# Wider release groups on TensorE, sixteen sort buffers in four sets, a reordered sort and a one-product bias, in a graph-network and expert kernel

## The diff under test

1. The weight fold leaves the start. TensorE runs it between the two directions; the folded bias uses banks of its own, so there is one evacuation by ScalarE, behind layer norm's copies.
2. GpSimd's constants are reordered: `spread_row` (128x6400) and `iota_half` come last, with semaphores of their own. VectorE starts on the edges as soon as they are in and waits for the constants only before `position`.
3. `positions` uses eight one-hot buffers. Counting releases four buckets at a time, placing two; TensorE can place into four pairs of banks. A merge is one instruction over both banks where it was two.
4. Layer norm runs between `positions(0)` and `positions(1)`.
5. The sort has 16 buffers in four sets, released by set of four tiles. In the in pass a visit is released once, after its sort tiles; the buffer index there is computed at run time.
6. The bias of the gates: high and low parts lie in partitions 0 to 3 and 32 to 35 of one operand, so one product replaces two in `rz_products` and in `n_products`. VectorE clears that operand once, and `flags` is wider.

```diff
 # GpSimd constants
-            pool.wait_ge(S["const_step"], 5)
-            g.affine_select(out=spread_row, in_=spread_row, compare_op=ALU.not_equal, fill=float(RADIX),
...
+            g.memset(spread_row, 0.0).then_inc(S["spread_ready"], 1)
...
 # VectorE
-            v.wait_ge(S["consts"], N_CONSTS)
             v.wait_ge(S["edges_in"], 16)
...
+                if d == 0:
+                    v.wait_ge(S["consts"], N_CONSTS)
                 step(e.tensor_scalar(position, iota_cols[:, 0:NS], float(P), pad_position[:, 0:1], ALU.mult, ALU.add))
...
-                def merge(k, half, q, m):
-                    v.wait_ge(S["onehot_used"], q)
+                def merge(k, pair, m):
+                    e.copy_predicated(two(position), two(slot_step[:, onehot_at + k, 0:NS].bitcast(U16)),
+                                      pairs[pair][:, :, 0:HS]).then_inc(S["merged"], 1)
+                    v.wait_ge(S["merged"], m)
                     v.sem_inc(S["turn"], 1)
-                    for h in range(2):
-                        cols = slice(h * HS, h * HS + HS)
-                        ins = e.copy_predicated(position[:, cols], slot_step[:, k, cols].bitcast(U16),
-                                                banks[2 + 2 * half + h][:, 0:HS])
-                    ins.then_inc(S["merged"], 1)
-                    v.wait_ge(S["merged"], m)
...
             positions(0)
+            layer_norm()
             positions(1)
-            layer_norm()
...
+            with v.Fori(0, SORT_GROUPS // SETS) as r:
+                for g_ in range(SETS):
+                    v.wait_ge(S["sort_used"], r * SETS + (g_ + 1))
+                    v.sem_inc(S["turn"], 1)
+                    for i in range(GROUP):
+                        k = g_ * GROUP + i
+                        sort_step(0, r * SORT_BUFS + k, i, lambda half: row_payload[:, k, half * P:half * P + P],
+                                  slot_step[:, k, :])
...
 # TensorE
-            pe.wait_ge(S["fold_in"], 11 * 16)
...
             pe.wait_ge(S["consts"], N_CONSTS)
             for d in range(2):
                 q0 = d * 2 * NB
+                if d == 1:
+                    pe.wait_ge(S["merged"], NB + 4)
+                    fold_weights()
+                    pe.wait_ge(S["fold_done"], 1)
...
+                with pe.Fori(0, NB // 8) as r:
+                    for h_ in range(4):
+                        pe.wait_ge(S["merged"], r * 8 + (d * NB + 2 * h_ + 2))
+                        for i in (2 * h_, 2 * h_ + 1):
+                            ins = place_bucket(bass.ds(r * 8 + i, 1), i, i % 4, r * 8 + (q0 + NB + i + 1))
+                        ins.then_inc(S["onehot_used"], 1)
...
+                buf = at_ * GROUP % SORT_BUFS + i
+                return sort_products(lambda half: row_payload[:, bass.ds(buf, 1), half * P:half * P + P
+                                                              ].rearrange("p a m -> p (a m)"),
+                                     lambda h: slot_step[:, bass.ds(buf, 1), h * HS:h * HS + HS + 1
+                                                         ].rearrange("p a m -> p (a m)"))
...
-                    ins.then_inc(S["node_onehot_used"], 1)
                     if d == 0:
                         for i in range(VISIT_TILES):
-                            sort_tile(at_ * VISIT_TILES + (past + i), i, at_)
+                            ins = sort_tile(at_ * VISIT_TILES + (past + i), i, at_)
+                    ins.then_inc(S["node_onehot_used"], 1)
...
-                    t.matmul(rz_bank[:], flags_T, bias_hi[:, 0:2 * D], start=False, stop=False, skip_group_check=True)
-                    t.matmul(rz_bank[:], flags_T, bias_lo[:, 0:2 * D], start=False, stop=True, skip_group_check=True
+                    t.matmul(rz_bank[:], flags_T, bias_pack[:, 0:2 * D], start=False, stop=True, skip_group_check=True
                              ).then_inc(S["rz_summed"], 1)
```

More of the change, by code:

```diff
@@ L45 @@
 VISIT_TILES = 3
-SORT_BUFS = 4
+GROUP = 4
+SETS = 4
+SORT_BUFS = GROUP * SETS
+COUNT_GROUPS = -(-NB // GROUP)
+PLACE_GROUPS = NB // 2
+GROUPS = COUNT_GROUPS + PLACE_GROUPS
+SORT_GROUPS = SORTED_TILES // GROUP
 STEPS = NS + 4
@@ L60 @@
 NE = 6
+BIAS_ROWS = 36
 G3 = 3 * D
@@ L75 @@
 assert 2 * ITERS + (NE - 1) * REGION_COLS - 2 * (NP // (2 * P)) + 1 <= LIST_COLS
-assert MORE == NB - 3 and SORTED_TILES % SORT_BUFS == 0
+assert MORE == NB - 3 and SORT_GROUPS % SETS == 0 and NB % 4 == 2
 def gnn_moe_program(nc, x, edges, w, out, table, lists, means, routed):
@@ L86, in sem @@
             return ctx.enter_context(nc.semaphore(name))
-        banks = [ctx.enter_context(nc.psum_tensor(f"bank{i}", [P, 512], F32)) for i in range(8)]
+        pairs = [ctx.enter_context(nc.psum_tensor(f"bank{i}", [P, 2, 512], F32)) for i in range(4)]
+        banks = [pairs[i // 2][:, i % 2, :] for i in range(8)]
         iota_cols = sb("iota_cols", [P, STEPS], F16)
@@ L145, in gnn_moe_program @@
         bucket_i = sb("bucket_i", [P, 4], I32)
-        slot_step = carve("live", [SORT_BUFS, STEPS], F16)
+        carve("live", [GROUP * (STEPS // 2 + P)])
+        sort_words = (SORT_BUFS - GROUP) * (STEPS // 2 + P)
+        row_payload = over(region_at + 4 * (LIVE - sort_words), [SORT_BUFS, 2 * P], F16)
+        slot_step = over(region_at + 4 * (LIVE - sort_words + SORT_BUFS * P), [SORT_BUFS, STEPS], F16)
+        onehot_at = SORT_BUFS // 2
         iota_half = carve("live", [STEPS], F16)
@@ L169, in gnn_moe_program @@
         at["norm"] = at["sort"]
+        assert at["sort"] <= LIVE - sort_words
         ln_x = [carve("norm", [LB, D]) for _ in range(2)]
@@ L215, in gnn_moe_program @@
         gate_hi = carve("dense", [6, G3], F32R)
[L216 to L218 removed]
+        bias_pack = carve("dense", [G3 + D], F32R)[0:BIAS_ROWS, :]
+        weights = [(gate_hi, gate_lo[:], w_gate[:]), (bias_pack[0:4, :], bias_pack[32:36, :], gate_bias[:])]
         onehot_node = carve("dense", [OH, BATCH, P], F16)
@@ L531, in _ @@
                 act.dma_start(dst_, src_).then_inc(S["small_in"], 16)
[L533 to L540, removed]
             act.sem_inc(S["split_ready"], 2)
@@ L550, in _ @@
                                  ).then_inc(S["split_ready"], 1)
+            act.wait_ge(S["fold_summed"], 1)
+            for m in range(4):
+                a.copy(w_gate[:, m, 0:2 * D], banks[m][:, 0:2 * D])
+                a.copy(w_gate[:, m, 2 * D:G3], banks[4 + m // 2][:, m % 2 * D:m % 2 * D + D])
+            a.copy(gate_bias[0:2, 0:2 * D], banks[6][0:2, 0:2 * D])
+            a.copy(gate_bias[0:2, 2 * D:G3], banks[7][0:2, 0:D]).then_inc(S["fold_done"], 1)
             def hi_mean_step(q, k):
@@ L559, in _, with slot_steps @@
                 act.sem_inc(spill_landed[k], 16)
-            def slot_steps(d, t, k, u):
-                act.wait_ge(S["sort_used"], u)
-                a.activation(slot_step[:, k, :], iota_half, ACT.Sign, scale=-1.0, bias=slot_of[d][:, bass.ds(t, 1)]
+            def slot_steps(d, t, out_):
+                a.activation(out_, iota_half, ACT.Sign, scale=-1.0, bias=slot_of[d][:, bass.ds(t, 1)]
                              ).then_inc(S["column_ready"], 1)
             act.wait_ge(S["half_ready"], 2)
[L567 to L570, removed]
+            act.wait_ge(S["merged"], 2 * NB + 4)
+            act.wait_ge(S["table_stored"], NB // LB + 2)
+            with act.Fori(0, SORT_GROUPS // SETS) as r:
+                for g_ in range(SETS):
+                    act.wait_ge(S["sort_used"], r * SETS + (g_ + 1))
+                    act.sem_inc(S["turn"], 1)
+                    for k in ACT_TILES:
+                        slot_steps(0, r * SORT_BUFS + (g_ * GROUP + k), slot_step[:, g_ * GROUP + k, :])
             act.wait_ge(S["decoded"], 1)
@@ L579, in visit_step @@
             def visit_step(j, b, past):
-                t_ = (b + j) * VISIT_TILES + (past + 1)
-                slot_steps(1, t_, 1, t_ + (SORTED_TILES + 2))
+                at_ = b + j
+                act.wait_ge(S["node_onehot_used"], at_ + (OH + 1 - SETS))
+                act.sem_inc(S["turn"], 1)
+                slot_steps(1, at_ * VISIT_TILES + (past + 1),
+                           slot_step[:, bass.ds(at_ * GROUP % SORT_BUFS + 1, 1), :].rearrange("p a m -> p (a m)"))
             def bucket_steps(j, k, more, later=True):
@@ L843, in positions, with onehot @@
                 step(e.tensor_copy(pay_lo[d], s1))
+                if d == 0:
+                    v.wait_ge(S["consts"], N_CONSTS)
                 step(e.tensor_scalar(position, iota_cols[:, 0:NS], float(P), pad_position[:, 0:1], ALU.mult, ALU.add))
-                def onehot(b, k, q, number=iota_bucket):
-                    v.wait_ge(S["onehot_used"], q)
-                    e.tensor_scalar(slot_step[:, k, 0:NS], bucket, number[:, b], None, ALU.is_equal
+                def onehot(b, k, number=iota_bucket):
+                    e.tensor_scalar(slot_step[:, onehot_at + k, 0:NS], bucket, number[:, b], None, ALU.is_equal
```

(112 more changed lines are left out.)

144 lines of the change are left out of this document (78 added, 66 removed).

## What the kernel has to compute

```python
def reference(x, src, dst, ...):            # x [6250, 256], 100000 edges, dst sorted
    h = layernorm(x)
    # one convolution, run once per direction of the edges
    def conv(x, W, b, src, dst, n):
        msgs = (x @ W.T + b)[src]
        agg, cnt = segment_sum(msgs, dst, n), segment_sum(ones, dst, n)
        return agg / maximum(cnt, 1)[:, None]
    inputs = concat([conv(h, W_in, b_in, src, dst, 6250), conv(h, W_out, b_out, dst, src, 6250)])
    gi, gh = inputs @ W_ih.T + b_ih, h @ W_hh.T + b_hh        # GRU gates
    r, z = sigmoid(i_r + h_r), sigmoid(i_i + h_i)
    x = x + (1 - z) * h + z * tanh(i_n + r * h_n)
    # router, softmax, top 2 of 6 experts; each expert three 256x256 layers with relu
    return x + combined(layernorm(x))
```

## Baseline

| | before |
|---|---|
| median of 3 runs | 3282.35 us (3272.03 to 3287.7) |
| profiled execution, its own time | 3277.89 us |
| span of the profile | 3276.2 us |
| busy: PE, PEld, DVE, ACT, POOL | 76%, 46%, 66%, 26%, 71% |
| PE, DVE, POOL busy in 1000 to 1300 us (in pass) | 234.96, 225.27, 232.56 us |
| PE granted clock in the same stretch | 0.98 |
| POOL's last scatter issue starts (line 373) | 677.33 us |

### One profiled run, no edit

The page is one execution under the profiler, slowest core; times in us unless marked ns, Lnnn a source line. Parts: engine busy times, 40 slices in busy tenths (PEclk is TensorE's granted clock), DMA queues, the critical chain, the costliest instruction groups (busy, mean ns, idle before and its releaser), DMA issues. The chain is left out here.

```text
span 3276.2 us, 65985 instructions
## 1 busy us (share of the span) xinstructions
PE 2488.4 (76%) x14280; PEld 1515.5 (46%) x14281; DVE 2156.6 (66%) x7271; ACT 851.3 (26%) x1324; POOL 2313.4 (71%) x2222
## 2 busy tenths in 40 slices
PE   6461399937888777778776888888888888489895
PEld 2120255514444344334432555555555555377774
DVE  5888899847777777777775566666666766622221
ACT  0001477612222222222221111111111111144442
POOL 3077777767777777777775777777777777067785
PEclk9886699979999999999997899999999999789998
DMA  2002200043333333333332444444444444134443
GB/s 76 0 1 65 81 0 1 0 129 104 106 106 104 99 103 106 101 97 106 105 107 87 125 128 125 127 122 127 127 124 127 127 127 126 32 70 78 80 78 52
DMA packets 167882, 293.76 MB, mean 90 GB/s; under 512 B 46612, under 2 KB 112917, under 8 KB 167831
## 3 DMA queue, kind: packets, MB, share of 16 engines
q0 software_dynamic: 109056, 235.68, 26.9%
q10 hardware_dynamic: 38566, 36.42, 3.4%
q1 hardware_dynamic: 20208, 21.15, 2.1%
HBM read 250.60 MB, written 42.49 MB: 89 GB/s over the span
## 5 line engine op out<-in xcount | busy, mean ns | idle before, releaser
L406 POOL DMA_INDIRECT ring<-split_rows,live x784 | 815.7, 1040 | 250.8 <-issue 233.2
L1506 PE MATMUL bank<-live,live 128*128 128x393 f16 x4728 | 869.9, 337 | 113.3 <-DVE live L929 113.3
L406 POOL DMA_INDIRECT over<-split_rows,gather_row x784 | 777.4, 992 | 238.8 <-issue 235.8
L1506 PEld LDWEIGHTS bank<-live,live 128*128 128x128 f16 x4728 | 446.6, 99 | 463.8 <-DVE live L929 117.5
L373 POOL DMA_INDIRECT list<-sort,sort x384 | 397.3, 1035 | 255.0 <-DVE sort L912 127.9
L925 DVE TENSOR_SCALAR live<-iota_cols,live,live 128x128 f16<-128x128 f16 x1564 | 418.2, 326 | 89.7 <-PE bank L1506 86.5
L1572 PE MATMUL bank<-ring,dense 128*128 x980 | 279.3, 386 | 212.6 <-SPq L501 123.7
L563 ACT ACTIVATE live<-live,live 128x788 f16<-128x788 f16 x245 | 233.2, 952 | 767.8 <-PE bank L1506 724.9
L1572 PE MATMUL bank<-over,dense 128*128 x980 | 289.6, 398 | 151.4 <-issue 73.2
L1573 PE MATMUL bank<-ones_col,dense 128*128 128x1 f16 x1960 | 329.1, 168 | 0.0
L1572 PEld LDWEIGHTS bank<-ring,dense 128*128 x980 | 96.1, 98 | 372.7 <-issue 282.1
(11 more groups left out here) (297 smaller groups left out, 3566.0 us busy)
## 6 DMA issues: line engine op xcount, KB each, us to landing
ring<-split_rows,live POOLq DMA_INDIRECT x784
over<-split_rows,gather_row POOLq DMA_INDIRECT x784
dense<-in_x ACTq DMA_DIRECT2D x52, 128.0 KB
dense<-in_edge_means ACTq DMA_DIRECT2D x52, 128.0 KB
routed_rows<-dense ACTq DMA_DIRECT2D x25, 264.0 KB
norm<-in_x SPq DMA_DIRECT2D x10, 640.0 KB, 5.5
split_rows<-norm SPq DMA_DIRECT2D x10, 640.0 KB, 4.1
in_edge_means<-dense ACTq DMA_DIRECT2D x50, 128.0 KB
```

Source lines behind the costliest of these rows:

```text
L406: g.indirect_dma_start(out=rings[d][:, i % ring_slots[d], :], out_offset=None, in_=table[:], in_offset=bass.IndirectOffsetOnAxis(ap=gather ...
L1506: ins = t.matmul(bank[h][:, 0:HS + 1], row_payload[:, k, half * P:half * P + P], slot_step[:, k, h * HS:h * HS + HS + 1], start=False, sto ...
```

## Measured

Change in run time: -1.2%.

The changed kernel takes 3241.22 us (median of 9 runs, 3236.88 to 3249.85), beside 3281.59 us for the kernel before (10 runs). The ratio is 0.9884, with a 95% interval of 0.9869 to 0.9900: 40 us faster. The profiled execution took 3234.02 us, its span is 3232.3 us.

What follows compares the result with a forecast made beforehand. The prediction took GpSimd to bound most of the kernel, its gathers in both passes and its scatters. An earlier start (23 us) and cheaper placing (10 us) move the scatters 33 us: 3282 - 33 = 3249 us, range 3230 to 3271 us.

Steps and rivals of the forecast that it cites:

- the start of the scatters: First scatter of the sorted list: about 33 us earlier, 23 us from the start and 10 us from placing; everything behind follows.
- the lengths of the scatters and of the two passes: Scatters back to back, 784 gathers per pass at 1.36 us (in) and 1.30 us (out): no saving counted.
- GpSimd bounds both passes and the sort of d = 0.: GpSimd idles only for issue between gathers; in the sort VectorE waits 33.5 us for the scattered list before decode(0).
- Faster releases are off the path, so they are given nothing.: In both passes, faster releases and deeper sort buffers shorten only TensorE and VectorE, off the path: 0 us.
- The edge arithmetic starts at once and counting at 16 us: 23 us saved.: At the start: edge arithmetic from about 8 us, counting about 16 us, placing near 43 us, not 66.0 us.
- The 2 us allowed for a cold TensorE: In counting at the start: a TensorE that is cold may cost 2 us.
- Placing at 1.48 us for a bucket, 10 us saved.: Placing 50 buckets: 1.69 us each to 1.48 us, by pairs, eight buffers and one merge instruction; 10 us saved.
- The bias in one product is worth nothing.: The gates' bias: a cheaper product shortens only work off the path, so 0 us.
- Sort tiles with addresses computed at run time may make TensorE the bound.: In pass, strongest contrary case: 0.25 us over in 245 visits costs 61 us, gives 3310 us; slower by over 0.5%: 0.06.

## Review

### Why the prediction was right in its time and wrong in its sum

The time forecast was 3249 us, with 3230 to 3271 us as range, and 3241.2 us was measured. That the time came within 8 us of the forecast is luck, as two errors nearly cancelled: the start of the scatters gained 12.1 us where 33 were forecast, and the lengths of the scatters and of the two passes, forecast at no change, shrank by 32.6 us in the profiled executions.

The main cause of the measured outcome is in the sort's release. GpSimd's transfers set the span from the first scatter to the last gather, and one issue took 0.95 us when VectorE was idle but 1.2 to 1.5 us when it started under certain VectorE instructions. Before the change VectorE was released tile by tile, waiting for TensorE 111 times, and 163 of the in pass's 784 gathers started under its 128x512 one-hot; released by set and by visit with 16 buffers VectorE waits no more, and only 103 gathers start so. With that release, its four buffers and their fixed addresses alone put back, the kernel took 3259.4 us (ratio 0.9933, against 0.9884), the in pass 1049.2 us instead of 1031.6 us. Which of the three does it was not separated. It is worth 16 to 18 us of the 40. The second cause is the first scatter, 12.1 us earlier. With VectorE's wait for all constants and the fold ahead of the counting put back it came 3.5 us later; of the rest 4.3 us are cheaper placing, and some 4 us an earlier and shorter fold, by the traces. Some 10 us of the 40 have no owner. With the release put back, and transfers without contention as long as before (949 ns), the profiled execution still had an in pass shorter by 4.2 us than the kernel before, an out pass shorter by 4.2 us and scatters shorter by 1.8 us, and why is not shown. The out pass was 2 to 8 us shorter in every changed kernel, and the in pass moved between 1025 and 1038 us in kernels whose in pass has the same instructions, so a single profiled execution doesn't resolve these amounts.

Point by point:

- *GpSimd bounds both passes and the sort of d = 0.* Right. In every kernel where VectorE may be two visits or more ahead of TensorE, GpSimd's waits for TensorE in the in pass add up to 7.9 us at most, and decode(0) still waits 35.9 us for the scattered list.
- *Faster releases are off the path, so they are given nothing.* This step failed. The waits they remove are off the path, but VectorE's rhythm is not: it decides how many gathers start under its instructions. The trace before had the sign of it: a gather of the in pass took 1040 ns in the mean where the shortest took 945 ns, 75 us in sum. With the node one-hot written twice, on an engine idle for 26% of that pass, the in pass grew by 68 us, and its gathers took 1100 ns in the mean.
- *The edge arithmetic starts at once and counting at 16 us: 23 us saved.* Wrong by its size: placing began 7.8 us earlier. The edges were there at 5.9 us, but three steps of 0.57 us took about 6 us each under GpSimd's three long writes of a 128x6400 constant, which the change had moved to just that time. The sum had left this contention out, and its times hold without it: with the constant written by ScalarE counting began at 15.2 us and placing at 41.6 us, the first scatter started at 125.2 us instead of 141.8 us, and the kernel took 3219.3 us. The 2 us allowed for a cold TensorE came to 0.9 us: its counting took 18.8 us, not 18.0 us.
- *Placing at 1.48 us for a bucket, 10 us saved.* It took 79.9 us for 50 buckets, 1.60 us each, 4.3 us saved. A merge in one instruction takes 1.03 us where two halves took 1.06 us, and the handshake between merges stayed.
- *The bias in one product is worth nothing.* Right: with the products run twice the out pass took 1010.3 us against 1011.8 us, and the kernel 3234.0 us.
- *Sort tiles with addresses computed at run time may make TensorE the bound.* It did not come: GpSimd's waits for TensorE were 6.7 us in the in pass, 5.5 us before. TensorE does become the bound when VectorE may be one visit ahead only: 3368.6 us, with 154 us of such waits.

The Trainium skill, "SBUF — State Buffer", section "Who interferes with whom", says that VectorE and GpSimd share one pair of memory ports by an exclusive lock, taken by whichever is first for its whole instruction: by VectorE's copies, casts and `tensor_scalar` operations in their faster modes, and, against GpSimd instructions that read that memory, by VectorE's instructions with two inputs there. The traces agree with it in two places: 5.8 to 6.2 us for VectorE's 0.57 us under GpSimd's writes, and 1.33 to 1.48 us for GpSimd's 0.95 us under VectorE's one-hot of two inputs. They don't show that a gather holds the ports for its whole duration: in the kernel before, the 146 node one-hots that began within 0.9 us after a gather's start lasted 0.68 to 0.69 us. Had I applied that section to the reordered constants, the error of the start would have been seen before the run.

### What to carry to other kernels

When GpSimd's indirect transfers set the time, look at the spread of their durations as well as at their waits: the shortest is the price, and what the mean has above it was nearly all VectorE's doing here, and moved without any work being removed. VectorE, off the path, still acted on GpSimd, so a start that is moved forward must be checked for what the neighbour does at that time; here the large constant was better written by ScalarE, by 22 us. And give VectorE a lead of more than one group where releases are grouped, as a lead of one cost 4% here.

### What was not expected of the hardware

- A gather is lengthened by what VectorE has in progress when it starts, and hardly by what comes later. In the kernel before, node one-hots that began 500 to 750 ns after a gather's start left it at 950 ns (59 cases); those that began 1150 to 1200 ns after one start, that is just ahead of the next, made that next gather 1542 ns long (26 cases). Where VectorE was idle at the start, a node one-hot that began within the first 500 ns left the gather at 945 to 950 ns (40 cases).
- The gather is longer by about what is left of the node one-hot at its start. In the kernel before it was 39 ns in the mean with under 200 ns left (56 cases), 344 ns with 400 to 500 ns left (41 cases) and 594 ns with 600 to 700 ns left (34 cases).
- Of the one-hots, those of 128x128 cost little when a gather starts under them (17 ns in the mean of 279 cases after), those of 128x788 cost 179 ns (126 cases) and the 128x512 comparison of two inputs 200 ns (103 cases).
- It works the other way too: a VectorE cast of 0.57 us lasted 6.13 us under GpSimd's 6.02 us instruction. A gather does it in part of its time only. In the kernel before, 128x788 one-hots that began 500 to 600 ns after a gather's start lasted 510 ns in the mean (88 cases), those that began within its first 500 ns 419 ns (165 cases).
- Doubling one 0.69 us VectorE instruction in 245 visits raised the time by 63 us, though what gathers lost under node one-hots rose by 14.7 us only: what they lost under the sort tiles' 128x788 one-hots, which were not touched but fell at other times, rose by 62 us.
